# Layer 0's routing by four groups, and sixteen pieces of its experts' weights split in the first cross attention

**Profiler page.** How to read it: one execution, slowest core, us unless ns; L and a number is a source line. 1 busy time by engine, 2 the same in 40 slices (tenths; PEclk the granted TensorE clock), 3 DMA queues, 4 the chain that set the end, 5 groups by cost and what they waited for, 6 DMA issues and landing times. The chain is left out here.

```text
span 1479.8 us, 28723 instructions
## 1 busy us (share of the span) xinstructions
PE 1067.4 (72%) x8703; PEld 818.3 (55%) x8704; DVE 852.7 (58%) x2011; ACT 664.1 (45%) x2339; POOL 706.1 (48%) x835
## 2 busy tenths in 40 slices
PE   3777688865289999993789865898775003999960
PEld 1554566653178889882566643565554002888750
DVE  1553567655146555551788754676865971557773
ACT  1221577741045455451576742866641331555540
POOL 2776455532678500003666543543366783006675
PEclk9899999975589999996999996998775555999995
DMA  8324233300244311103100006554513662668873
GB/s 288 87 71 135 73 121 128 128 1 21 92 136 133 109 43 46 54 22 113 30 23 20 15 15 100 101 108 79 113 69 100 229 212 89 192 188 255 257 225 94
DMA packets 129948, 159.43 MB, mean 108 GB/s; under 512 B 13840, under 2 KB 106318, under 8 KB 129856
## 3 DMA queue, kind: packets, MB, share of 16 engines
q1 hardware_dynamic: 113648, 118.63, 28.3%
q0 software_dynamic: 14848, 38.59, 8.5%
q10 hardware_dynamic: 1360, 1.05, 0.5%
HBM read 88.72 MB, written 72.88 MB: 109 GB/s over the span
## 5 line engine op out<-in xcount | busy, mean ns | idle before, releaser
L2328 POOL DMA_INDIRECT se_got<-back,m_place x96 | 99.8, 1040 | 124.4 <-DMA back<-se_yr 96.0
L1177 ACT ACTIVATE ha_p<-ha_sc,ha_nm 128x128 f32<-128x128 f32 x256 | 91.6, 402 | 68.3 <-PE ha_tp L1302 50.0
L446 POOL DMA_INDIRECT sa_got<-back_rows,place x32 | 32.9, 1028 | 179.3 <-POOLq L33 170.5
L1806 DVE TENSOR_TENSOR gb_hb<-gb_ph,sp_b 128x512 f32<-128x512 f32 x92 | 63.7, 692 | 93.3 <-PE gb_ph L1890 91.3
L950 POOL TENSOR_TENSOR ha_p<-ha_p,ha_rz 128x512 f32<-128x512 f32 x64 | 65.8, 1048 | 107.6 <-DVE ha_rz L1000 107.6
L609 ACT ACTIVATE sa_p<-sa_sc,sa_nm 128x128 f32<-128x128 f32 x256 | 90.8, 389 | 35.3 <-DVE sa_nm L490 32.1
L609 ACT ACTIVATE xa_p<-xa_sc,xa_nm 128x128 f32<-128x128 f32 x256 | 90.8, 389 | 27.3 <-PE xa_tp L694 15.8
L1890 PE MATMUL gb_ph<-gb_xh,sp_wh 128*128 128x256 bf16 x368 | 101.5, 276 | 0.7 <-issue 0.7
L1890 PE MATMUL gb_ph<-gb_xh,sp_wl 128*128 128x256 bf16 x368 | 101.5, 276 | 0.0
L1890 PE MATMUL gb_ph<-gb_xl,sp_wh 128*128 128x256 bf16 x368 | 101.5, 276 | 0.0
L437 POOL TENSOR_TENSOR xa_p<-xa_p,xa_rz 128x512 f32<-128x512 f32 x64 | 65.1, 1042 | 66.9 <-DVE xa_rz L494 66.9
(11 more groups left out here) (441 smaller groups left out, 3380.8 us busy)
## 6 DMA issues: line engine op xcount, KB each, us to landing
sent<-sp_zero SPq DMA_DIRECT2D x8, 2048.0 KB, 7.9
se_xr<-sent SPq DMA_DIRECT2D x64, 256.0 KB, 3.3
back<-se_yr SPq DMA_DIRECT2D x64, 256.0 KB, 3.6
m_stage<-in_L_ffn_w SPq DMA_DIRECT2D x32, 384.0 KB, 4.7
sp_stage<-in_L_ffn_w SPq DMA_DIRECT2D x32, 256.0 KB, 2.6
sp_stage<-in_L_ffn_w POOLq DMA_DIRECT2D x32, 256.0 KB, 3.0
sent_rows<-sp_zero SPq DMA_DIRECT2D x1, 5888.0 KB, 19.3
gb_xr<-sent_rows SPq DMA_DIRECT2D x23, 256.0 KB, 2.9
```

The source lines that it names most:

```text
L1177: op = act.activation(p[:, b, j, :], sc[b][:, j, :], ACT.Exp, bias=nm[:, b, j:j + 1], accum_out=z[:, b, j:j + 1])
L1806: dve.tensor_tensor(hb[:, u % 2], ph[u % 4][:], b1, ALU.add).then_inc(S["biased"], 1)
L2328: pool.indirect_dma_start(out=got[:, t, c, :], out_offset=None, in_=M["back"][0:2 * done[k] * P, :], in_offset=bass.IndirectOffsetOnAxis(a ...
```

**Starting point.**

| | us |
|---|---|
| median of 3 runs (1473.27 to 1482.44) | 1480.48 |
| the profiled execution's own time | 1481.63 |
| its span in the profile | 1479.8 |
| first cross attention, about | 150 to 316 |
| routing, about | 316 to 408 |
| expert stage of layer 0, about | 408 to 660 |

**Computes.**

```python
def _L0_xattn_ref(q, k, v, Wq, bq, Wk, bk, Wv, bv, Wo, bo):
        ...
        qh = (q @ Wq.T + bq).reshape(B, S, H, Hd).transpose(0, 2, 1, 3)
        kh = (k @ Wk.T + bk).reshape(B, S, H, Hd).transpose(0, 2, 1, 3)
        vh = (v @ Wv.T + bv).reshape(B, S, H, Hd).transpose(0, 2, 1, 3)
        scores = jnp.einsum('bhqd,bhkd->bhqk', qh, kh) / jnp.sqrt(jnp.float32(Hd))
        attn = jax.nn.softmax(scores, axis=-1)
        out = jnp.einsum('bhqk,bhkd->bhqd', attn, vh)
        ...
def _L0_ffn_ref(x, router_w, w1, b1, w2, b2):
        ...
        router_probs = jax.nn.softmax(x_flat @ router_w.T, axis=-1)
        top_k_probs, top_k_idx = jax.lax.top_k(router_probs, TOP_K)          # TOP_K = 2, E = 8
        top_k_probs = top_k_probs / (top_k_probs.sum(axis=-1, keepdims=True) + 1e-08)
        cw = (jax.nn.one_hot(top_k_idx, E, dtype=x.dtype) * top_k_probs[..., None]).sum(axis=1)
        for e in range(E):
            h = new_gelu(x_flat @ w1[e].T + b1[e])
            output = output + cw[:, e:e + 1] * (h @ w2[e].T + b2[e])
...
x = x + _L0_attn_ref(_layernorm(x), ...)
x = x + _L0_xattn_ref(_layernorm(x), ctx_1024, ctx_1024, ...)
x = x + _L0_ffn_ref(_layernorm(x), ...)
x = x + _L1_attn_ref(_layernorm(x), ...)
x = x + _L1_xattn_ref(_layernorm(x), ctx_1024, ctx_1024, ...)
x = x + _L1_ffn_ref(_layernorm(x), ...)
return x
```

**Modification.** In the cross attention, SP issues two loads of weight pieces behind each context load, and POOL splits one piece behind each step's scaling, so pieces 32 to 47 are done there and the expert stage is left with 48 to 63:

```diff
-def softmax_attention(nc, K, xs, W, pre, ctx_dram=None, causal=False, G=None, loads=(), clear=None):
+def softmax_attention(nc, K, xs, W, pre, ctx_dram=None, causal=False, G=None, loads=(), clear=None, split=None):
...
                 sp.dma_start(cT[:], ctx_dram[:, :, 0:HK].rearrange("k p t -> p k t")).then_inc(S["ctx_in"], 16)
                 zeros(bass.ds(0, rows))
+                pieces_load(sp, split, 0, NG * IN_LINEAR, HT)
                 with sp.Fori(1, 2 * NG) as g:
                     sp.wait_ge(S["v_full"], g)
                     sp.dma_start(cT[:], ctx_dram[:, :, bass.ds(g * HK, HK)].rearrange("k p t -> p k t")).then_inc(S["ctx_in"], 16)
                     zeros(bass.ds(g * rows, rows))
+                    pieces_load(sp, split, g, NG * IN_LINEAR, HT)
...
                     if follows:
                         scale(i, t + 1)
+                    if split is not None:
+                        pieces_split(pool, split, i, (NG * IN_LINEAR, TG), (t,))
```

```diff
+def route_normed_weights(dve, M, L, g):
+    mine = tiles_of(M["rw"], g)
+    link(dve, M, dve.scalar_tensor_tensor(out=L["pr"][:], in0=L["mark"][:, :, 0:M["NE"]], scalar=-FAR, in1=L["cand"][:, :, 0:M["NE"]],
+                                          op0=ALU.is_equal, op1=ALU.mult))
+    link(dve, M, dve.tensor_reduce(L["zs"][:], L["pr"][:], AX.X, ALU.add))
+    link(dve, M, dve.tensor_scalar(L["zs2"][:], L["zs"][:], 1e-8, None, ALU.add))
+    link(dve, M, dve.reciprocal(L["zs"][:], L["zs2"][:]))
+    link(dve, M, dve.tensor_tensor(mine, L["pr"][:], L["zs"][:].unsqueeze(2).to_broadcast([P, TG, M["NE"]]), ALU.mult))
...
+def route_send(pool, M, k, xn, picks):
+    g, a, _ = M["rounds"][k]
+    for q in picks:
+        t, c = a + q // M["TOP"], q % M["TOP"]
+        at = bass.IndirectOffsetOnAxis(ap=M["place"][:, g * TG + t, c:c + 1], axis=0)
+        pool.indirect_dma_start(out=M["sent"], out_offset=at, in_=xn[:, t, :], in_offset=None, bounds_check=M["NB"] * M["ROWS"] - 1,
+                                oob_is_err=False).then_inc(M["scattered"][k], 16)
+def picks_of(M, k):
+    _, a, b = M["rounds"][k]
+    return range((b - a) * M["TOP"])
...
+def route_blocks(nc, K, xs, R, M):
+    NE, TOP, NB = M["NE"], M["TOP"], M["NB"]
     with ExitStack() as ctx:
         def sb(n, s, d=F32):
...
+            return ctx.enter_context(nc.sbuf_tensor("r0_" + n, s, d))
         def pb(n, s, d=F32):
...
+            return ctx.enter_context(nc.psum_tensor("r0_" + n, s, d))
+        xn = [sb(f"rows{g}", [P, TG, C]) for g in range(NG)]
+        Bs = [norm_buffers(sb, f"n{g}", xn[g]) for g in range(NG)]
+        M.update(s0=M["s"], links=[0], rounds=[(g, 0, TG) for g in range(NG)], NR=NE, ROWS=BR, own=sb("own", [P, 1]), blocks=sb("blocks", [P, 1]),
+                 ones=sb("ones", [P, NE]), cnt=sb("cnt", [P, 2, NE]), cap=sb("cap", [P, 2, NE]), after=sb("after", [P, NE]),
+                 ends=sb("ends", [P, NG + 1, NE]), key=sb("key", [P, NT, NE]), p8=sb("p8", [P, NT, 8]),
+                 sel=sb("sel", [P, TG, NE], BF16), wt=M["rw"])
+        L = route_scratch(sb, M)
+        block_i = sb("block_i", [P, 1], mybir.dt.int32)
+        eq, eq2 = (sb(n, [P, TG, TOP, NE]) for n in ("eq", "eq2"))
+        sums = sb("sums", [P, TG, TOP])
+        before = sb("before", [P, NG, NE])
+        owner_scratch = [sb(n, [P, 1]) for n in ("count", "whole", "rounds")]
+        cwT = sb("cwT", [NE, TG, P])
         mx = [pb(f"mx{b}", [P, 512]) for b in range(2)]
...
+        small = pb("small", [P, 512])
+        lg = small[:, 0:TG * NE].rearrange("p (t e) -> p t e", t=TG)
+        rank = pb("rank", [P, TG, NE])
+        tot = pb("tot", [P, NE])
+        pt = pb("pt", [NE, TG, P])
+        pbias = [pb(f"pbias{b}", [P, 512]) for b in range(2)]
+        S = named_semaphores(ctx, nc, "r0", NORM_SEMS + " iotas full emptied logits shifted exped chosen counted placed chain own_ready own_turned"
+                             " weighed cw_turned cwT bias added " + " ".join(f"scattered{g}" for g in range(NG)))
+        M["s"], M["scattered"] = S, [S[f"scattered{g}"] for g in range(NG)]
         block = ctx.enter_context(nc.Block())
...
         @block.gpsimd
         def _(pool):
...
+            pool.iota(block_i[:], pattern=[[0, 1]], base=0, channel_multiplier=BR).then_inc(S["iotas"], 1)
             pool.wait_ge(K["s"]["consts"], K["n_consts"])
...
+            for g in range(NG):
+                norm_pool(pool, S, Bs[g], K, g)
+            for g in range(NG):
+                pool.wait_ge(S["placed"], g + 1)
+                route_send(pool, M, g, xn[g], picks_of(M, g))
+            for g in range(NG):
+                pool.wait_ge(M["scattered"][g], 16 * len(picks_of(M, g)))
         @block.vector
         def _(dve):
...
+            def biased(g):
+                for t in range(g * TG, g * TG + TG):
                     dve.wait_ge(S["bias"], t + 1)
                     dve.tensor_tensor(xs[:, t, :], xs[:, t, :], pbias[t % 2][:, 0:C], ALU.add).then_inc(S["added"], 1)
...
+            norm_stats(dve, S, Bs[0], xs, 0)
+            dve.wait_ge(S["iotas"], 1)
+            dve.tensor_copy(M["blocks"][:], block_i[:])
+            dve.memset(M["ones"][:], 1.0)
+            for n in ("cnt", "cap", "after", "ends"):
+                dve.memset(M[n][:], 0.0)
+            route_padding(dve, M, L)
+            norm_apply(dve, S, Bs[0], xs, 0)
+            for g in range(1, NG):
+                norm_stats(dve, S, Bs[g], xs, g)
+            for g in range(NG):
+                dve.wait_ge(S["logits"], g + 1)
+                route_shift(dve, M, L, lg).then_inc(S["shifted"], 1)
+                if g + 1 < NG:
+                    norm_apply(dve, S, Bs[g + 1], xs, g + 1)
+                route_softmax(dve, M, L, R, g)
+                route_choose(dve, M, L)
+                route_normed_weights(dve, M, L, g)
+                dve.wait_ge(S["counted"], g + 1)
+                link(dve, M, route_ranks(dve, M, L, g, rank, tot[:]))
+                route_round(dve, M, L, g)
+            route_owners(dve, M, before, *owner_scratch)
+            dve.sem_inc(S["weighed"], 1)
+            for g in range(NG):
+                route_shares(dve, M, g, eq, eq2, sums, 1.0)
+                biased(g)
+            dve.wait_ge(S["own_turned"], 1)
+            dve.tensor_copy(M["owner"][:], small[0:1, 256:256 + NB])
         @block.scalar
         def _(act):
...
+            for g in range(NG):
+                for half in range(2):
+                    act.wait_ge(S["full"], 2 * g + half + 1)
+                    act.activation(L["rxT"][:, :, half * 2 * P:(half + 1) * 2 * P].rearrange("p c (a n) -> p a c n", a=2),
+                                   mx[half][:].rearrange("p (a c n) -> p a c n", a=2, c=KC), ACT.Copy).then_inc(S["emptied"], 1)
+                act.wait_ge(S["shifted"], g + 1)
+                act.activation(L["ex"][:], L["sh"][:], ACT.Exp).then_inc(S["exped"], 1)
+            for g in range(NG):
+                act.wait_ge(S["cw_turned"], g + 1)
+                if g:
+                    act.wait_ge(S["bias"], g * TG)
+                act.activation(cwT[:], pt[:], ACT.Copy).then_inc(S["cwT"], 1)
         @block.tensor
         def _(pe):
...
+            def turn(g):
+                for half in range(2):
+                    pe.wait_ge(S["normed"], g * TG + 2 * half + 2)
+                    if g:
+                        pe.wait_ge(S["emptied"], 2 * g - 1 + half)
+                    for a in range(2):
+                        for c in range(KC):
+                            op = pe.transpose(mx[half][:, (a * KC + c) * P:(a * KC + c + 1) * P],
+                                              xn[g][:, 2 * half + a, c * P:(c + 1) * P], K["ident"][:])
+                    op.then_inc(S["full"], 1)
             pe.wait_ge(K["s"]["weights"], 16 * K["n_weights"])
             pe.wait_ge(K["s"]["consts"], K["n_consts"])
...
+            turn(0)
+            for g in range(NG):
+                if g:
+                    pe.wait_ge(S["shifted"], g)
+                for half in range(2):
+                    pe.wait_ge(S["emptied"], 2 * g + half + 1)
+                    op = route_logits(pe, L, R, lg, (2 * half, 2 * half + 1))
+                op.then_inc(S["logits"], 1)
+                if g + 1 < NG:
+                    turn(g + 1)
+                pe.wait_ge(S["chosen"], g + 1)
+                if g:
+                    pe.wait_ge(S["placed"], g)
+                route_counts(pe, K, M, g, rank, tot[:]).then_inc(S["counted"], 1)
+            pe.wait_ge(S["weighed"], 1)
+            pe.wait_ge(S["shifted"], NG)
+            pe.wait_ge(S["own_ready"], 1)
+            pe.transpose(small[0:1, 256:256 + P], M["own"][:], K["ident"][:]).then_inc(S["own_turned"], 1)
+            for g in range(NG):
+                if g:
+                    pe.wait_ge(S["cwT"], g)
                 for t in range(TG):
...
+                    op = pe.transpose(pt[:, t, :], M["rw"][:, g * TG + t, :], K["ident"][:])
```

(174 more changed lines are left out.)

301 lines of the change are left out of this document (30 added, 271 removed).

**After the run.** The edit cost 2.3% of the run time.

| | before | after |
|---|---|---|
| median of the runs, us | 1481.46 (4 runs, 1473.27 to 1484.46) | 1515.06 (4 runs, 1512.67 to 1516.76) |
| ratio after to before | | 1.0234, 95% interval 1.0197 to 1.0271 |
| span of the profiled execution | 1479.8 | 1510.5 |
| last residual row added by the cross attention (start) | 314.98 | 368.86 |
| the experts' first rows read | 406.78 | 439.32 |

What follows compares the result with a forecast made beforehand. The prediction took PE to bound the expert stage, and added 35 us for cross attention and took off 12 for routing: 1480.5 + 35 - 12 = 1503.5 us. It predicted 1503 us, range 1484 to 1516.

Steps and rivals of the forecast that it cites:

- The wait itself: Cross attention: context refill moves from 221.4 to about 228, keys from 224.5 to about 231, 6.5 us a half.
- What a late context costs behind the wait: Cross attention: refills 2 to 7 held, 39 us, less what ScalarE does ahead, say 35 us lost.
- a credit of 4 us for work done ahead: Cross attention: ScalarE's work ahead lowers the loss from 39 us to say 35.
- The routing: Routing stage: sends from near 337 to near 380, bias additions end near 391 to 397; 7 to 16 us gained, say 12.
- The expert stage: Expert stage: sixteen fewer pieces give nothing, as PE bounds it.
- The sum: Whole kernel: 1480.5 + 35 - 12 = 1503.5 us.
- The rival: Cross attention: late refill absorbed by work done ahead, only routing counts, 1468 or 1462 us; no separate chance stated.

**Why the direction was foreseen and both sizes were off.**

**The main cause of the outcome.** The 2.3% are lost by the order of work on SP. The change put two weight loads behind each refill of the one context tile, and the second may only be issued when GpSimd has split the piece before last. In the half that was read, SP issued the first of the two loads at 234.65 us and stood before the second until 244.86, so the next refill was issued 6.7 us late against the rest of the half, PE waited 6.95 us for the context, and a half (two of the sixteen steps) took 28.44 us instead of 19.34. With the same loads issued one half later, so that their wait was over 13 us before the next refill was due, and everything else kept, a half took 19.34 us again and the kernel 1458.3 us, against 1515.1 with the change and 1480.8 before. The sixteen splits, their 2.1 us each on GpSimd and their 4 MB of loads cost nothing that can be seen.

**The wait itself.** Predicted: by the loop counts, a refill (the load of the next half's context into the one tile) waits for a split, and the matmuls that project the keys from it start 6.5 us later in each of six halves. Measured: 7.1 us later, in six halves. This step held. Most of the 0.6 us between the two is the landing: from the refill's issue to the keys it took 3.53 us instead of 3.15, with a piece load issued just ahead of it. The Trainium skill, page "DMA: Bandwidth & Descriptors", section "Anatomy of one DMA — SWDGE (gpsimd) path", says that DMA engines do not wait on semaphores and that a wait is served by the sequencer that issues. The traces agree, for loads that SyncE issues: the refill needed nothing from the split that ended at 244.69 us and was still not issued before 245.82, behind the load that did need it, and with the order of SyncE's program changed it was issued on time.

**What a late context costs behind the wait.** Predicted: 39 us in six halves, less what ScalarE does ahead, say 35. This is the term that was wrong: the stage lost 53.9 us. The step that failed is the assumption that a late context costs its wait less a credit of 4 us for work done ahead, and nothing behind the wait. Nothing was given back, as PE's program has the turns of the scaled units behind the key matmuls: PE stood at these, and ScalarE was 8.2 us idle before its next copy. And each half lost another 2.0 us, which the prediction put at nothing: after 6.9 us without work, PE's granted clock was 0.53 for the next 5 us (1.00 in the kernel before), and the time from the keys to the next scaling grew from 5.41 to 7.41 us. 7.1 + 2.0 = 9.1 us a half, 54.6 in six. In the kernel before with only a wait added that held the refill (1511.5 us, one run), PE stood for 3.5 us at a granted clock of 1.00 and lost 1.4 us more behind it, at 0.62. So a wait without any split or load brings such a loss behind it. The Trainium skill, page "TensorE: Matmul & The Clock Gate", section "Loop structure matters more than you think", names as the bad order a loop with a long DMA wait between every matmul, in which TensorE goes cold. This trace agrees for one wait in each half, with 1.00 before the wait and 0.53 after it.

**The routing.** In the second part of the change, predicted: 7 to 16 us gained, say 12, with the sends over at 380, the bias additions last and ending at 391 to 397. The order held: the sends ended first and the bias additions last. The size was off: the stage went from 91.8 to 70.5 us, 21.3 gained. A group's chain on DVE took 9.0 us (places at 388.3, 397.3 and 406.2), the fourth 7.8, where 9 to 12 was taken; and the bias additions ended 69.5 us after the last row of the cross attention (438.4 - 368.9), where the prediction had 76 to 82. Part of this miss lay in the prediction's own sum: a first group's places at 337, three more chains of 9 to 12 us and 20 us of bias additions give 384 to 393, and not 391 to 397. Put behind the kernel before's last row of the cross attention (315.0), the measured 69.5 us give 384.5. Behind them only 0.9 us passed until the experts' rows were read, while 5.1 us passed behind the last send before the change. With the grouped routing and no loads or splits in the cross attention the stage took 70.8 us, so this gain doesn't hang on the other part.

**The expert stage.** Predicted: sixteen fewer pieces there give nothing, as PE bounds it. From the experts' first read to the end of the span it was 1.8 us less, less than the 3.4 us by which two kernels with the same program from there on differed, so this held for the change as a whole. It leaves out what the early splits are for: with grouped routing and no early splits PE waited 15.4 us for pieces, and the kernel took 1476.6 us.

**The sum.** 1480.5 + 35 - 12 = 1503.5 was predicted. With the measured terms it is 1480.5 + 53.9 - 21.3 - 1.8 = 1511.3; the spans differ by 30.7 us and the medians by 33.6, the profiled execution being the fastest of the four after the change. Both terms were too small, by 18.9 and 9.3 us, and the errors partly cancelled. That 1515.1 still lies inside the stated 1484 to 1516 is luck: with the routing's gain at the predicted 12 us the kernel would have taken about 1524. The rival, that the late refill is absorbed and the kernel takes 1468 us, or 1462 with all of the routing's gain (the stated 16 us give 1464.5), didn't come about; with that refill on time the kernel took 1458.3 us.

**What to carry to other kernels.**

Before a load is added to a queue that also refills a single buffer, ask what the load waits for, and when the next refill behind it is due: here the same loads, issued one half later, still waited, but were through 13 us before the next refill and cost nothing, while issued one half earlier they held it for 6.7 us. A wait that is put on PE can cost more than its length, since the matmuls behind it may run at the lower clock; here 2.0 us for a wait of 7. When a plan's order of work changes (here the blocks' order by expert), look for what was prepared in the old order: without the early splits, the expert stage took back 15 of the 21 us that the routing gained.

**What the runs showed of the hardware that was not expected.**

The price of PE's idle time beyond its length: 6.9 us of it (granted clock 0.85 over the wait) were followed by 5 us at 0.53 and 2.0 us lost, 3.5 us of it (1.00 over the wait) by 4.5 us at 0.62 and 1.4 us lost. In the shorter one the clock fell only after the matmuls had started again. Half the wait cost about two thirds of what the longer one lost by the clock. The mean of a key matmul over the stage was 422 ns before, 572 after the change, 531 with the refill held by a wait alone and 418 with the loads one half later. Also, the sixteen splits on GpSimd left the scalings between them as they were (1042 ns each in the kernel before, after the change and with the loads one half later), and their loads beside the 2 MB of zeros left the refills' landing time, from issue on, at a median of 3.1 us with the loads one half later, as in the kernel before. With a piece load issued right ahead of the refill it was 3.4.
